# A third weight group loaded ahead of the token stages, and two pairs of m kept in SBUF

## The edit

The ring of w1 gets a third place in space that is free in the token stages (`early_at`), so that group 2 is loaded once the normalised input has left it, ahead of the first store of m in SyncE's queue. m of the last two pairs is read where it was computed (`m_home`), and is neither stored nor reloaded. For that, `ht` moves into the space of `ex`, and `oe` gets space of its own. The waits on the stores of m follow their new number.

```diff
+KEPT = NP - 2
...
         res = [carve(P) for _ in range(2)]
+        early_at = cut["w"]
+        carve(2 * HW)
+        oe = [carve(P) for _ in range(2)]
...
-        w1_at = [w_at, rows_at + HW, rows_at + 3 * HW]
+        w1_at = [w_at, rows_at + HW, early_at]
...
+        def m_home(p):
+            return mm_[p % 2] if p >= KEPT else m4[p % M_RING]
+
-        ht = [arena_w[:, mm_at + HW + i * HID:mm_at + HW + (i + 1) * HID].rearrange("p (k m) -> p k m", k=HC)
-              for i in range(2)]
-        oe = [arena_w[:, mm_at + HW + i * P:mm_at + HW + (i + 1) * P] for i in range(2)]
+        ht = [ex[:, i * HID:(i + 1) * HID].rearrange("p (k m) -> p k m", k=HC) for i in range(2)]
...
                 elif g == 2:
-                    wait_for(sp, m_ready, NP)
-                    wait_for(sp, mt_ready, NP)
-                    wait_for(sp, m_out[0], 16 * (NP // 2))
+                    wait_normed(sp, NGROUPS - GPC + 2)
...
-            for q in range(1, NP):
-                store_m(q - 1)
+            load_w1(2)
+            for q in range(KEPT):
+                store_m(q)
             wait_summed(sp)
...
             load_w1(0)
             load_w1(1)
             load_w2(0)
-            store_m(NP - 1)
             load_w2(1)
             load_w2(2)
-            load_w1(2)
...
-            for p in range(M_RING, NP):
+            for p in range(M_RING, KEPT):
                 load_m(p)
...
             for p in range(NP):
-                wait_for(pe, m4_here[p % M_RING], 16 * (p // M_RING + 1))
+                if p < KEPT:
+                    wait_for(pe, m4_here[p % M_RING], 16 * (p // M_RING + 1))
+                else:
+                    wait_for(pe, m_ready, p + 1)
...
-                                         m4[p % M_RING][b * E:b * E + E, h * 512:h * 512 + 512], start=True, stop=True)
+                                         m_home(p)[b * E:b * E + E, h * 512:h * 512 + 512], start=True, stop=True)
...
-            act.wait_ge(m_out[0], 16 * (NP // 2))
...
-            dve.wait_ge(m_out[1], 16 * (NP // 2))
+            dve.wait_ge(m_ready, NP)
```

More of the change, by code:

```diff
@@ L524, in _ @@
             for i in range(2):
-                wait_for(sp, m_out[i], 16 * (NP // 2))
+                wait_for(sp, m_out[i], 16 * (KEPT // 2))
             for p in range(M_RING):
```

## What the kernel has to compute

```python
# x: (256, 128, 32, 32)
x = x + conv_ref(ln_c(x), P, lam, gamma, beta)   # einsum, leaky relu, batch norm over the whole batch
t = x as tokens (256, 1024, 128)
# ffn_ref(ln_t(t)): 64 experts, each takes its top 8 tokens of every image
logits = einsum('bsd,ed->bse', x, gate_w) + gate_b
probs  = softmax(logits, axis=1)                  # over the tokens
vals, idx = top_k(probs, 8)                       # the dense form m: (image, expert, token), 8 non-zero per expert
pooled = einsum('bked,bke->bed', gathered, topv)
h   = gelu(pooled @ weight1[e] + bias)            # weight1: (64, 129, 512)
out = h @ weight2[e] + bias                       # weight2: (64, 513, 128)
outputs.at[flat_idx].add(out * topv)              # here: m^T @ out for each image
t = t + outputs
```

## Where the time went without the edit

| what | value |
|---|---|
| time, median of 3 | 1111.46 us (1111.27 to 1111.97) |
| the profiled execution's own time | 1113.1 us |
| its span, slowest core (core 1) | 1111.6 us |
| spans of the 8 cores | 1098.5 to 1111.6 us |
| busy: PE, DVE, ACT, POOL | 57%, 80%, 68%, 65% |
| DMA, whole span | 225.02 MB, mean 202 GB/s |
| DMA, 800 to 820 us (token stages) | 0.75 busy, 159 GB/s |
| DMA, 980 to 1000 us (expert stage) | 1.01 busy, 316 GB/s |
| DMA, 1040 to 1060 us (between the two) | 0.85 busy, 247 GB/s |

### One profiled run, no edit

One profiled execution on the slowest core, in us unless ns is written; L12 is line 12 of the kernel. 1 busy time (PEld: TensorE's weight loads), 2 busy tenths in 40 slices (PEclk: granted clock), 3 DMA queues, 4 the chain that ended last, 5 costly groups with the idle time before them and its releaser, 6 DMA issues.

```text
span 1111.6 us, 41074 instructions; the slowest of 8 cores (1098.5 to 1111.6 us)
## 1 busy us (share of the span) xinstructions
PE 638.4 (57%) x16033; PEld 505.4 (45%) x16033; DVE 889.3 (80%) x1977; ACT 753.1 (68%) x1463; POOL 721.9 (65%) x1640
## 2 busy tenths in 40 slices
PE   0046655646555565565465566447887777667373
PEld 0035544545445455444455445336777664434221
DVE  5799999999999999989989977978999971111184
ACT  2669999999999999989989997436656542000010
POOL 3868889989989989979979985037777751000000
PEclk9995676576676667666766655558989998888698
DMA  8966566466475575465475530047776749999899
GB/s 267 255 228 204 187 229 226 158 232 227 156 262 195 184 260 180 165 255 185 165 267 183 185 119 4 3 78 141 147 143 144 147 107 292 322 322 319 259 358 338
DMA packets 70094, 225.02 MB, mean 202 GB/s; under 512 B 4300, under 2 KB 8268, under 8 KB 69772
## 3 DMA queue, kind: packets, MB, share of 16 engines
q1 hardware_dynamic: 58156, 187.77, 50.0%
q0 software_dynamic: 4608, 16.78, 9.0%
q10 hardware_dynamic: 7136, 17.83, 4.7%
HBM read 196.15 MB, written 26.08 MB: 200 GB/s over the span
## 4 chain that ended last, share of the span: by engine, by line
DVE 26%; DMA 24%; PE 16%; issue 13%; ACT 12%; POOL 5%; ACTq 1%; DVEq 1%; SPq 0%; POOLq 0%
DVE arena_s L969 14%; DMA arena_g<-rest_tiles 9%; DVE arena_s L1004 6%; ACT arena_g L810 6%; DMA arena_w<-weight 6%; PE ps L567 4%; DMA arena_w<-rest_tiles 4%; DMA arena_g<-own_x 3%; POOL arena_g L1189 3%; PE ps L747 2%; ACT pooled L777 2%; DMA arena_g<-own_tiles 2%; DVE arena_g L1017 2%; PE ps L629 2%; ACT arena_w L777 1%
## 5 line engine op out<-in xcount | busy, mean ns | idle before, releaser
L581 PE MATMUL ps<-arena_g,arena_w 64*64 64x128 f32 x3584 | 193.2, 388 | 157.7 <-POOL arena_g L1189 66.4
L567 PE MATMUL ps<-arena_g,arena_w 32*32 32x128 f32 x9216 | 187.7, 356 | 127.8 <-issue 66.5
L581 PEld LDWEIGHTS ps<-arena_g,arena_w 64*64 64x64 f32 x3584 | 172.3, 202 | 182.9 <-issue 182.8
L1189 POOL TENSOR_SCALAR arena_g<-arena_w,arena_s 128x128 f32<-128x128 f32 x568 | 245.3, 459 | 4.4 <-POOL arena_s L1181 4.4
L1189 POOL TENSOR_SCALAR arena_g<-arena_g,arena_s 128x128 f32<-128x128 f32 x568 | 246.8, 459 | 0.5 <-POOL arena_s L1181 0.5
L567 PEld LDWEIGHTS ps<-arena_g,arena_w 32*32 32x32 f32 x9216 | 140.8, 122 | 167.1 <-issue 154.2
L810 ACT ACTIVATE arena_g<-arena_w,arena_s 128x128 f32<-128x128 f32 x448 | 180.4, 491 | 17.5 <-POOL arena_s L1181 17.4
L969 DVE BATCH_NORM_STATS2 arena_s<-arena_g 128x6 f32<-128x256 f32 x512 | 170.0, 410 | 23.2 <-DMA arena_g<-rest_tiles 21.0
L810 ACT ACTIVATE arena_g<-arena_g,arena_s 128x128 f32<-128x128 f32 x448 | 179.8, 487 | 4.7 <-POOL arena_s L1181 4.5
L969 DVE BATCH_NORM_STATS2 arena_s<-arena_w 128x6 f32<-128x256 f32 x512 | 169.7, 409 | 11.0 <-DMA arena_w<-rest_tiles 11.0
L1004 DVE BATCH_NORM_STATS2 arena_s<-arena_w 128x6 f32<-128x512 f32 x224 | 136.1, 670 | 2.5 <-ACT arena_w L777 2.5
(11 more groups left out here) (153 smaller groups left out, 1004.5 us busy)
## 6 DMA issues: line engine op xcount, KB each, us to landing
arena_g<-rest_tiles SPq DMA_DIRECT2D x28, 2048.0 KB, 13.9
arena_w<-rest_tiles SPq DMA_DIRECT2D x27, 2048.0 KB, 9.2
arena_w<-weight SPq DMA_DIRECT2D x32, 1024.0 KB, 13.4
arena_g<-own_x POOLq DMA_DIRECT2D x31, 512.0 KB, 5.9
out<-arena_g ACTq DMA_DIRECT2D x31, 512.0 KB, 11.9
arena_w<-own_tiles SPq DMA_DIRECT2D x4, 2048.0 KB, 8.8
arena_g<-own_tiles SPq DMA_DIRECT2D x4, 2048.0 KB, 11.9
m_scratch<-arena_w SPq DMA_DIRECT2D x16, 512.0 KB, 2.8
```

The costliest lines, as they stand in the source:

```text
L567: last = pe.matmul(half[S * j:S * j + S, w * 512 + b * COLS:w * 512 + (b + 1) * COLS], pw[rows, j * QUADS + q, w % 2, :], z[g % 2][rows, : ...
L581: last = pe.matmul(half[2 * S * c:2 * S * c + 2 * S, at:at + 2 * COLS - 1:2], both[rows, j * QUADS + q, :], z[g % 2][rows, :, :, (4 * q + ...
L1189: last = pool.tensor_scalar(home(n)[:, k, :, :], raw(n)[:, k, :, :], r[:, s:s + 1], nmr[:, s:s + 1], ALU.mult, ALU.add)
```

## Timing with the edit

The edit hardly moved the run time (-0.27%).

The changed kernel takes 1109.13 us (median of 16 executions, 1104.63 to 1111.69), and the kernel before, run beside it, 1111.58 us (16 executions, 1109.8 to 1113.83). The ratio is 0.9973 with a 95% interval from 0.9961 to 0.9984: 3.0 us faster, between 1.8 and 4.3 us.

A forecast was written before the change was run, and what follows sets the result against it. The prediction took a backlog of transfers to set the end, and the wait for TensorE's first output to limit gains in the weight stream: 1111.5 - 3.0 (last stage) - 0.5 (stream front) = 1108.0 us, range 1105.2 to 1110.2.

The forecast's parts named there:

- 3.0 of it in the last stage: Last stage (1050 to 1111 us), bounded by queued transfers: two m reloads fewer, 1.05 MB at 352 GB/s, saves 3.0 us.
- 0.5 in front of the expert stage: Front of the weight stream, before w2(3) issues at 941.20 us: 1.5 MB less to carry counts for only 0.5 us.
- the obvious sum of 4.7 us: Front of the weight stream: 1.5 MB at about 0.32 MB/us gives 4.7 us; refused because that space can't be refilled.
- The feared loss of bandwidth: Weight stream after longer idling: 319 GB/s falling to 305 over 28 MB costs 4.0 us, about 1112.5 us; chance slower 0.04.
- the 937 us foreseen: Ahead of w2(3): DMA engines go idle at about 937 us, while the other 25 MB still start at 941 us.

## Looking back

### Why the prediction was right

The forecast was 1108.0 us, a gain of 3.5 us, 3.0 of it in the last stage and 0.5 in front of the expert stage. Measured were 1109.13 us and a gain of 3.0 us (ratio 0.9973, 0.9961 to 0.9984).

**The main cause: two transfers fewer in a last stage whose end is a backlog of stores.** VectorE's last add ended 13.1 us before its core did (mean of eight cores), with the DMA engines 0.95 busy on the mean up to 1.5 us before the end. No compute engine sets the end there: the stores still have to drain. The change removes two of the five reloads of m that fall into this stage, 2 x 0.524 = 1.05 MB; the backlog shrank to 10.3 us, by 2.8 us, where 1.05 MB at 352 GB/s had been put at 3.0. The time from the first matmul of that stage to the last add stayed at 48.6 and 48.3 us. With m kept and nothing else changed the kernel was already at a ratio of 0.9969, with a backlog of 10.5 us; with only the early load added, and all m stored and reloaded, the backlog was 13.2 us. And four more transfers of 0.524 MB that nothing reads took the kernel from 0.9973 to 1.0023 of the kernel before, 5.6 us for 2.1 MB where the bandwidth said 6.0, with a backlog of 15.7 us.

**The early weight load gives little or nothing, though it takes 1 MB out of a stage that is full of transfers.** The prediction refused the obvious sum of 4.7 us (1.5 MB at 0.32 MB/us), because the ring of three places has nothing further to fetch until TensorE's first output frees one. This held. The first load that has to wait for an output is w2 of group 3. In the 6 us before it was issued the DMA engines were 0.99 busy, and 0.56 in the changed kernel: what had been transfer became idling. The load itself went out at 940.29 us beside 941.20 on the slowest cores. Nor did TensorE gain by having its first weights sooner: in the 40 us ahead of that load it waits for no weights on any of the eight cores, before or after the change. The kernel with m kept and the load late was as fast (0.9969) as the one with both (0.9973). The early load alone measured 0.9987 (0.9971 to 1.0002), which leaves room for anything from nothing to 3 us, so the 0.5 us put down for it is neither confirmed nor refuted as a size. What speaks for a small one is the idling, and that the stretch behind that load was no shorter with the early load alone (78.4 us) than without it (77.9 us).

**A byte behind that point is worth about its price at the bandwidth.** With 0.79 MB left out of w1 of group 8, in the middle of the same stream, the kernel came to 0.9951, 2.5 us below the changed one's 0.9973, as 0.79 MB at 0.319 MB/us gives. The two intervals together allow 0.3 to 4.6 us, and beside the kernel with m kept alone, timed in the same rounds, it is only 1.3 us. The stream behind the waiting load was 2.0 to 2.5 us shorter than in the three other kernels of those rounds, and this is the better measure. So the same kind of load cost close to its bytes over the bandwidth in one place, and little or nothing in the other.

**The feared loss of bandwidth didn't come.** The prediction's way to a slower kernel was that the cores, idle longer and then asking at once, would fall from 319 to 305 GB/s. The changed kernel moved 322, 319 and 316 GB/s in the three windows of 20 us from 960 to 1020 us, the kernel before 316, 316 and 319. On the mean of the eight cores it was 320 and 318 GB/s. The price put on the loss, 4.0 us, was worked out for 28 MB; the 25 loads from the waiting one on are 26.2 MB, which makes 3.8 us.

**What the prediction overlooked** changed nothing. It said nothing of the biases and the first weight loads going out earlier. But SyncE's queue is served in order, and stood before the biases waiting for the next to last m to be ready just to store it. Without that store the first bias load went out at 902.10 us instead of 912.57, and the first w1 on the mean of the cores some 11 us earlier (897.2 instead of 908.3). They were in time before as well, since TensorE's first matmul of the stage waited for ScalarE (0.94 us) and not for them. The DMA engines were partly idle sooner than the 937 us foreseen: the share on core 3 was 0.72 at 932 to 936 us, where it had been 0.97 on core 1 of the kernel before. That the earlier loads did this is argued and not shown alone.

### What to carry to other kernels

Price a removed transfer by what the queue does next. If the freed bandwidth can be used by a request that is already waiting, expect bytes over bandwidth; if the next request hangs on a compute engine that isn't waiting for data itself, as behind the full ring here, expect next to nothing, however full the stage looks on average. And when the last compute ends well before the kernel does, look for reads that share the final stretch with the stores: each cost about its bytes over the bandwidth here, although TensorE and VectorE went through the stage in nearly the same time with and without them (48.3 to 49.3 us).

### What the runs showed of the hardware

The bandwidth that a core gets rises at the end, and only on the core of a pair that ends later. The changed kernel's core 3 moved 359 GB/s at 1060 to 1080 us and 420 GB/s at 1095 to 1100, with the same DMA share of 1.03; the kernel with m kept, on core 2, went to 420 GB/s at 1100 to 1105 us. The spans of two neighbours in the changed kernel, and the window from 12 to 3 us before the end of each, core 2 first:

```profile
core 2: 1093.5 us, clock 0.732
core 3: 1104.2 us, clock 0.743
```

```profile
1081.50:1090.50 9.00, 0.00 (x0) 0.00 (x0) 1.77 (x2) 0.00 (x0) 0.00 (x0) 0.71 0.99 341
1092.20:1101.20 9.00, 0.17 (x2) 0.00 (x0) 2.60 (x3) 0.00 (x0) 0.00 (x0) 0.73 1.02 415
```

The same holds for the pairs of cores 0 and 1, 2 and 3, 4 and 5, 6 and 7 in all six profiles, 24 pairs. In windows of 3 us over those last 12 to 3 us, the core with the longer span reached 381 to 425 GB/s, and the one with the shorter span never more than 363. So the rise goes with a neighbour that has finished. That it is the cause is not shown by a run of its own, as none took a neighbour away. The Trainium skill, in "Perfetto Trace Analysis", section "Roofline", gives 358 GB/s as the share of a core when both cores of a pair use the memory, and about 435 GB/s as the limit of one core's 16 DMA engines when it is alone. The traces agree with both levels, a little below each: 348 GB/s on core 3 from 1066 to 1080 us, 420 at the end. A mean over 20 us can mix the two: on core 1 of the kernel before, the 359 GB/s of 1060 to 1080 us hold a stretch of 411 GB/s from 1066 to 1075, whose cause stays open. For a reader of traces it means that the DMA share says whether the engines have work, not how much they move, and that a slow core's tail is a little cheaper than the middle's rate suggests.

The cores of one execution differ by more than the change is worth (1090.3 to 1104.2 us in the changed kernel's profile), and which core is last changes from one execution to the next. A difference of 3 us was found in a single profile only by taking the mean of one stretch over all eight cores.
